# Late output: ScalarE scales q, a DMA adds p from DRAM, TensorE turns the sum one unit later

**Profile.** The page is one execution under the profiler, slowest core; times in us unless marked ns, Lnnn a source line. Parts: engine busy times, 40 slices in busy tenths (PEclk is TensorE's granted clock), DMA queues, the critical chain, the costliest instruction groups (busy, mean ns, idle before and its releaser), DMA issues.

```text
span 6630.7 us, 108223 instructions
## 1 busy us (share of the span) xinstructions
PE 5047.4 (76%) x35320; PEld 4635.9 (70%) x35320; DVE 5429.1 (82%) x6453; ACT 4779.8 (72%) x5203; POOL 1760.3 (27%) x1201
## 2 busy tenths in 40 slices
PE   6968887688858888588867888588876877466643
PEld 5757776688848888578857888588866777466642
DVE  1349998699968999699987999699997999599961
ACT  0118887588858888488866888488876888588851
POOL 0022222422233222322214222322214222333310
PEclk9989999899979999799989999799988999788865
DMA  3635554577756777477756777477765666455556
GB/s 115 196 123 169 177 176 150 163 241 245 246 166 204 248 248 241 134 250 249 248 181 195 249 251 242 134 240 251 247 196 176 220 222 223 131 187 180 183 184 228
DMA packets 874519, 1344.72 MB, mean 203 GB/s; under 512 B 38704, under 2 KB 694096, under 8 KB 857936
## 3 DMA queue, kind: packets, MB, share of 16 engines
q1 hardware_dynamic: 837456, 1208.16, 53.2%
q0 software_dynamic: 36864, 134.23, 10.7%
HBM read 671.16 MB, written 536.87 MB: 182 GB/s over the span
## 4 chain that ended last, share of the span: by engine, by line
PE 31%; ACT 18%; DMA 17%; issue 16%; DVE 14%; POOL 3%; SPq 1%; DVEq 0%; ACTq 0%; POOLq 0%
PE even L530 12%; DMA xa<-in_x_dram 7%; DMA x1t<-logs 6%; PE h_ps L511 5%; PE g_ps L488 4%; ACT logs L706 3%; PE odd L530 2%; PE even L532 2%; ACT logs L735 2%; DMA hr<-h_scratch 2%; DVE ut L1013 2%; DMA qd<-q_scratch 2%; PE g_ps L489 2%; ACT logs L722 2%; ACT odd L706 2%
## 5 line engine op out<-in xcount | busy, mean ns | idle before, releaser
L530 PE MATMUL even<-band,t 128*128 128x128 f32 x12288 | 1891.2, 286 | 470.5 <-ACT logs L706 313.2
L530 PEld LDWEIGHTS even<-band,t 128*128 128x128 f32 x12288 | 1660.9, 201 | 525.0 <-issue 448.9
L387 POOL TENSOR_TENSOR t<-t 128x1024 f32<-128x1024 f32 (+3 forms) x800 | 1339.6, 1686 | 1157.6 <-DVE logs L997 1114.6
L706 ACT ACTIVATE logs<-even,col 128x1024 f32<-128x1024 f32 x512 | 571.0, 1115 | 945.5 <-PE even L530 944.8
L511 PE MATMUL h_ps<-mix,xt 128*128 128x256 f32 x4096 | 994.2, 386 | 183.3 <-ACT xt L693 182.6
L428 POOL DMA_DIRECT2D x1t<-logs x256 | 226.4, 884 | 2933.4 <-DVE ut L1013 2863.6
L511 PEld LDWEIGHTS h_ps<-mix,xt 128*128 128x128 f32 x4096 | 737.5, 190 | 313.6 <-ACT xt L693 233.3
L488 PE MATMUL g_ps<-xa 128*128 128x257 f32 x2048 | 652.5, 401 | 259.5 <-DMA xa<-in_x_dram 259.4
L532 PE MATMUL even<-band,t 128*128 128x128 f32 x4096 | 791.9, 275 | 0.0
L892 DVE CUSTOM_DVE_ANT_0 h_out<-h_ps,shift,mx 128x512 f32<-128x512 f32 x512 | 382.9, 748 | 361.3 <-PE h_ps L511 356.7
L532 PEld LDWEIGHTS even<-band,t 128*128 128x128 f32 x4096 | 621.9, 192 | 0.0
(11 more groups left out here) (184 smaller groups left out, 10311.4 us busy)
## 6 DMA issues: line engine op xcount, KB each, us to landing
xa<-in_x_dram SPq DMA_DIRECT2D x256, 512.0 KB, 4.6
xb<-in_x_dram SPq DMA_DIRECT2D x256, 512.0 KB, 5.5
h_scratch<-h_out SPq DMA_DIRECT2D x128, 1024.0 KB, 7.0
hr<-h_scratch SPq DMA_DIRECT2D x256, 512.0 KB, 6.4
q_scratch<-ut SPq DMA_DIRECT2D x256, 512.0 KB, 2.7
x1t<-logs POOLq DMA_DIRECT2D x256, 512.0 KB, 5.1
p_scratch<-x1t SPq DMA_DIRECT2D x256, 512.0 KB, 3.1
pd<-p_scratch SPq DMA_DIRECT2D x256, 512.0 KB, 6.0
```

The lines of the kernel that those rows point to most:

```text
L387: ins = g.tensor_tensor(dst[:, hf, d:d + n, :], src[:, hf, d:d + n, :], src[:, hf, e:e + n, :], ALU.add)
L530: ins = t.matmul(o, src[:, hf, at, :], band[:, which, :], start=True, stop=(which < 3))
L706: a.activation(dst, src[:, :], ACT.Ln, bias=col[:, EPSR:EPSR + 1]).then_inc(log_ready[which], 1)
```

**Timings so far.**

- time, median of 3 runs: 6612.71 us (6608.85 to 6625.27)
- profiled execution: its time: 6632.39 us
- profiled execution: span: 6630.7 us
- TensorE (PE) busy: 5047.4 us (76%)
- VectorE (DVE) busy: 5429.1 us (82%)
- ScalarE (ACT) busy: 4779.8 us (72%)
- GpSimd (POOL) busy: 1760.3 us (27%)
- moved by DMA: 1344.72 MB, mean 203 GB/s
- TensorE's granted clock, mean of the span: 0.909 of full speed

**Reference program.**

```python
x = x + L0(gn(x), gamma)             # channel Gram matrix, softmax, mixing of channels
# layer 1, on h = the result above; gn() and min/max are over a whole image
xn = gn(h)
z = (xn - xn.min()) / (xn.max() - xn.min() + EPS)
log_m = stack([log(box_sum(z, k) + EPS) for k in (2, 4, 8, 16)])
alphas = (log_m * lr_c).sum(scales) / (lr_c ** 2).sum()
excite = sigmoid(relu(alphas.mean((1, 2)) @ w1 + b1) @ w2 + b2)   # needs all of an image
sim = (a * b).sum(-1) / (norm(a) * norm(b) + EPS)                 # a, b from log_m, alphas
y = sim * sigmoid(alpha_norm) + (1 - sim) * z * excite
out = h + xn + y
```

**Change tried.**

- The loads of a unit (`xa`, `xb`, `qd`) are issued by SyncE one unit ahead, before the stores of q and p of the unit at hand.
- In Cs, `ut` is written by one activation with scale and bias (`x1t` and its activation are gone). VectorE's last step writes q into `logs[3]`, and the accumulating DMA makes p in `ut`. ScalarE waits for both stores before it overwrites `logs[3]`, as before `ut`.
- In Ds, p is no longer loaded on its own, and VectorE's `p_plus_q` is gone. ScalarE scales q in place with a bias (`scale_q`), then GpSimd issues a DMA that adds p from DRAM to it (`add_p`). TensorE and ScalarE turn and copy the sum in the next unit. `qd` has four buffers in place of two.
- ScalarE begins a stage that has Ds only once `NE` of the image is ready; VectorE has a few more operations on columns between two stages.

```diff
@@ SyncE @@
             def store_pq(unit, n, hf):
                 sp.wait_ge(tail_done, unit + 1)
                 apart()
-                sp.dma_start(q_dram[unit], ut[:, hf, :]).then_inc(pq_stored[hf], 16)
-                sp.wait_ge(x1_summed[hf], 16 * (n + 1))
+                sp.dma_start(q_dram[unit], logs[:, hf, 3, :]).then_inc(pq_stored[hf], 16)
+                sp.wait_ge(p_summed[hf], 16 * (n + 1))
                 apart()
-                sp.dma_start(p_dram[unit], x1t[:, hf, :]).then_inc(pq_stored[hf], 16)
+                sp.dma_start(p_dram[unit], ut[:, hf, :]).then_inc(pq_stored[hf], 16)
...
                 if Ds:
...
-                    sp.wait_ge(o_filled, 2 * ud)
+
+                    sp.wait_ge(o_filled, 2 * ud + 2)
                     apart()
-                    sp.dma_start(pd[:, hf, :], p_dram[ud]).then_inc(pq_loaded[hf], 16)
-                    sp.dma_start(qd[:, hf, :], q_dram[ud]).then_inc(pq_loaded[hf], 16)
+                    sp.dma_start(qd[:, 2 * k + hf, :], q_dram[ud]).then_inc(q_loaded[2 * k + hf], 16)
...
-                if Ds and hf == 0 and not began:
+                if Ds and hf == 1 and not began:
+
                     sp.wait_ge(o_copied, 4 * nd + 1)
                     apart()
                     sp.dma_start(out_chunk[nd - 1], o_sb[:, 1 - k, :, :]).then_inc(o_stored[1 - k], 16)
+
+                if hf == 0:
+                    loads(s, i, k, 1, A, Bs, Ds)
+                elif k == 0:
+                    loads(s, i, 1, 0, A, Bs, Ds)
+                elif not last:
+                    loads(s, i + 1, 0, 0, A, Bs, Ds)
                 if Cs and not began:
                     store_pq(u - 2, nC - 1, hf)
@@ GpSimd @@
+            def add_p(unit, at):
+
+                pool.wait_ge(q_scaled, unit + 1)
+                apart()
+                g.dma_start(qd[:, at, :], p_dram[unit], accum_op=ALU.add).then_inc(sum_ready[at], 16)
...
+                            if Cs and not begin and not (last and k == 1 and hf == 1):
+                                half_chunk(i, k, hf)
+                            if Ds:
+                                add_p(u - 32, 2 * k + hf)
+                            if Cs and not begin:
+                                sum_p(u - 1, 1 - hf)
@@ TensorE @@
                 if d == 0:
-                    pe.wait_ge(sum_ready, unit + 1)
+                    pe.wait_ge(sum_ready[at], 16 * (i + 1))
...
-                if Ds:
-                    turn_back(2 * nd + hf, hf, 0)
+                if Ds and not first:
+                    turn_back(2 * nd + hf - 1, *behind(8 * (s - 3) + i, k, hf), 0)
@@ ScalarE @@
-                a.activation(ut[:, hf, :], odd[:, :], ACT.Identity, bias=col[:, NEGMIN:NEGMIN + 1]).then_inc(ut_ready, 1)
-                a.activation(x1t[:, hf, :], odd[:, :], ACT.Identity, bias=col[:, XK + hf:XK + hf + 1],
-                             scale=col[:, XS + hf:XS + hf + 1]).then_inc(x1_ready, 1)
-
-            def square_contrasts(unit, hf, steps):
+                a.activation(ut[:, hf, :], odd[:, :], ACT.Identity, bias=col[:, XK + hf:XK + hf + 1],
+                             scale=col[:, XS + hf:XS + hf + 1]).then_inc(ut_ready, 1)
+
+            def scale_q(i, k, hf):
+
+                at = 2 * k + hf
+                act.wait_ge(q_loaded[at], 16 * (i + 1))
+                a.activation(qd[:, at, :], qd[:, at, :], ACT.Identity, bias=col[:, KD + hf:KD + hf + 1],
+                             scale=col[:, NE + hf:NE + hf + 1]).then_inc(q_scaled, 1)
...
+                if Ds:
+                    scale_q(8 * (s - 3) + i, k, hf)
                 if tail:
-                    offset_and_x1(u - 1, nC if hf == 1 else nC - 1, 1 - hf)
+                    offset(u - 1, nC if hf == 1 else nC - 1, 1 - hf)
...
+                if Ds:
+                    act.wait_ge(gate_ready, s - 2)
@@ VectorE @@
-            def p_plus_q(n, unit, hf):
-                dve.wait_ge(pq_loaded[hf], 32 * (n + 1))
-                d.scalar_tensor_tensor(pd[:, hf, :], qd[:, hf, :], cols(NE)[:, hf:hf + 1], pd[:, hf, :],
-                                       ALU.mult, ALU.add).then_inc(sum_ready, 1)
...
-                d.scalar_tensor_tensor(ut[:, hf, :], logs[:, hf, 3, :], -1.0, ut[:, hf, :], ALU.add, ALU.mult).then_inc(tail_done, 1)
+                d.scalar_tensor_tensor(logs[:, hf, 3, :], logs[:, hf, 3, :], -1.0, ut[:, hf, :], ALU.add, ALU.mult
+                                       ).then_inc(tail_done, 1)
```

More of the change, by code:

```diff
@@ L47 @@
 ACT_PAIR, ACT_IMAGE = 24, 196
-DVE_MIN_PAIR, DVE_PAIR, DVE_IMAGE = 4, 32, 374
+DVE_MIN_PAIR, DVE_PAIR, DVE_IMAGE = 4, 32, 377
 class Count:
@@ L142, in mk_conv_preact @@
         (SUM, SQ, MEAN, VAR, RS, TMP, NMEAN, WGT, NMAX, ESUM, GR, DSM, MU, M2, M1, V1, R1, RI, NSP) = range(0, 38, 2)
-        GAM, INVP, EPSR, NEG2, MNP, RNG, INV, NEGMIN = 38, 39, 40, 41, 45, 46, 47, 48
-        XS, XK, GS, GB, NE, ACC, TACC = 49, 51, 53, 55, 57, 59, 61
+        GAM, FREE, EPSR, NEG2, MNP, RNG, INV, NEGMIN = 38, 39, 40, 41, 45, 46, 47, 48
+        XS, XK, GS, GB, NE, ACC, KD = 49, 51, 53, 55, 57, 59, 61
+        late = sb("late", [128, 6])
+        IV, KX, IVP = (slice(k, k + 2) for k in (0, 2, 4))
         cst = sb("cst", [128, 4])
@@ L186, in mk_conv_preact @@
         tail_done = sem("tail_done")
-        x1_summed = [sem("x1_summed0"), sem("x1_summed1")]
+        p_summed = [sem("p_summed0"), sem("p_summed1")]
         pq_stored = [sem("pq_stored0"), sem("pq_stored1")]
-        pq_loaded = [sem("pq_loaded0"), sem("pq_loaded1")]
-        sum_ready = sem("sum_ready")
+        q_loaded = [sem(f"q_loaded{j}") for j in range(4)]
+        q_scaled = sem("q_scaled")
+        sum_ready = [sem(f"sum_ready{j}") for j in range(4)]
         o_filled = sem("o_filled")
@@ L213, in mk_conv_preact, with behind @@
         block = ctx.enter_context(nc.Block())
+        def behind(i, k, hf):
+            at = 2 * k + hf
+            return (i, at - 1) if at else (i - 1, 3)
         def images(loop, turn):
@@ L248, in store_pq, with loads @@
                 apart()
-                sp.dma_start(q_dram[unit], ut[:, hf, :]).then_inc(pq_stored[hf], 16)
-                sp.wait_ge(x1_summed[hf], 16 * (n + 1))
+                sp.dma_start(q_dram[unit], logs[:, hf, 3, :]).then_inc(pq_stored[hf], 16)
+                sp.wait_ge(p_summed[hf], 16 * (n + 1))
                 apart()
-                sp.dma_start(p_dram[unit], x1t[:, hf, :]).then_inc(pq_stored[hf], 16)
-            def half_chunk(s, i, k, hf, A, Bs, Cs, Ds, first, last):
+                sp.dma_start(p_dram[unit], ut[:, hf, :]).then_inc(pq_stored[hf], 16)
+            def loads(s, i, k, hf, A, Bs, Ds):
                 n = 16 * s + 2 * i + k
-                nb, nC, nd = n - 16, n - 32, n - 48
-                u, ud = 2 * nC + hf, 2 * nd + hf
-                began = first and k == 0
+                nb, nd = n - 16, n - 48
+                ud = 2 * nd + hf
                 if A:
@@ L268, in half_chunk @@
                 if Ds:
[L269 to L272, removed]
-                    sp.wait_ge(o_filled, 2 * ud)
-                    apart()
-                    sp.dma_start(pd[:, hf, :], p_dram[ud]).then_inc(pq_loaded[hf], 16)
-                    sp.dma_start(qd[:, hf, :], q_dram[ud]).then_inc(pq_loaded[hf], 16)
+                    sp.wait_ge(o_filled, 2 * ud + 2)
+                    apart()
+                    sp.dma_start(qd[:, 2 * k + hf, :], q_dram[ud]).then_inc(q_loaded[2 * k + hf], 16)
+            def half_chunk(s, i, k, hf, A, Bs, Cs, Ds, first, last):
+                n = 16 * s + 2 * i + k
+                nb, nC, nd = n - 16, n - 32, n - 48
+                u = 2 * nC + hf
+                began = first and k == 0
                 if Cs and not (began and hf == 0) and not (last and (k, hf) != (0, 0)):
@@ L308, in turn @@
                             load_rows(first + m, 1 - m, hf)
+                if Ds:
+                    for p in pq_stored:
+                        sp.wait_ge(p, 32 * CHUNKS * (s - 2))
+                        apart()
+                loads(s, 0, 0, 0, A, Bs, Ds)
                 def pair(i, first, last):
@@ L422, in more_row_sums, with sum_p @@
                 add_rows(t8, t4, hf, k, 4)
-            def sum_x1(unit, hf):
+            def add_p(unit, at):
+                pool.wait_ge(q_scaled, unit + 1)
+                apart()
+                g.dma_start(qd[:, at, :], p_dram[unit], accum_op=ALU.add).then_inc(sum_ready[at], 16)
+            def sum_p(unit, hf):
                 pool.wait_ge(tail_done, unit + 1)
                 apart()
-                g.dma_start(x1t[:, hf, :], logs[:, hf, 4, :], accum_op=ALU.add).then_inc(x1_summed[hf], 16)
+                g.dma_start(ut[:, hf, :], logs[:, hf, 4, :], accum_op=ALU.add).then_inc(p_summed[hf], 16)
             def turn(s, A, Bs, Cs, Ds):
@@ L444, in turn, with half_chunk, pair @@
                             more_row_sums(1 - m, hf, 34 * image + 2 * m + hf + 1)
[L446 to L463, removed]
```

(67 more changed lines are left out.)

33 lines of the change are left out of this document (19 added, 14 removed).

**After the run.** Change in run time: -1.6%.

The changed kernel takes 6515.98 us, the median of four runs (6503.55 to 6520.55), and the kernel before 6618.86 us in runs beside it. The ratio is 0.9843, with a 95% interval of 0.9822 to 0.9863: faster by 1.6%, 103 us.

What follows compares the result with a forecast made beforehand. VectorE's work, then SyncE's order of loads and stores, bound the kernel before; ScalarE becomes the bound after. Gains of 204 us and overheads of 20 give 6613 - 204 + 20 = 6429 us, 8 times in 10 between 6340 and 6540.

Steps and rivals of the forecast that it cites:

- Stage 2: Stage without p_plus_q: goes from 20.8 to about 19.6 us a unit, bound by ScalarE and VectorE alike, for 38 us.
- ScalarE would be the next bound: Stages with all four passes: 18.5 us busy plus 1.72 idle, say 20.4 us a unit; five stages give 128 us.
- 0.87 had been the estimate: DMA share: the accumulating queue's extra 1.3 us a unit lift it from 0.78 to some 0.87, close to full.
- Stages 8 and 9: The two stages before the last: may give 0.6 us a unit, 38 us together.
- The last stage: Bound by its loads, it stays about as it is.
- Overheads of 20 us between stages: Sum turned back behind the last unit, wait for NE, longer column work: some 3 us an image, 20 in all.
- The strongest way to a slower kernel: ScalarE waits for slow accumulating DMA and stores before overwriting ut and logs: unit 21.7 us, time 6700 us; slower 0.06.

Runs made afterwards that it cites:

- the late output alone: Changed kernel with the loads of xa and xb put back to the start of their own unit, behind the store of p: 6631.86 us, ratio 1.0.

**Why the forecast was right, and where its terms were not.**

The forecast was 6430 us with a range of 6340 to 6540, faster. The kernel took 6515.98 us, ratio 0.9843 (0.9822 to 0.9863): inside the range and the right way, with 103 us gained where 183 were forecast.

**The main cause.** Before the change two bounds lay side by side in a unit of the stages with all four passes: VectorE's work, 20.2 us of a unit of 21.1, and SyncE's order, which put the load of xa behind the store of p and made TensorE wait. Each alone is worth little. With the loads issued one unit ahead and nothing else changed the kernel took 6560.92 us (ratio 0.9903), and stages 3 to 7 went from 21.09 to 20.83 us a unit, VectorE busy for 96% of them. With VectorE relieved, as in the changed kernel, and the loads of xa and xb left behind the store it took 6631.86 us (ratio 1.0), at 20.78 us a unit. Together they give 20.31 us: 121 us over five stages, more than the 40 and 47 us of the two by themselves. Stage 2, which had no work of VectorE to lose, gained 42 us with the loads ahead alone, 45 us in the changed kernel, and lost 12 us with xa late, which stays unexplained.

**That ScalarE would be the next bound: right.** The forecast was 18.5 us of work and 1.72 us of waiting for the second box sum, 20.4 us a unit, and 128 us for five stages. Measured were 20.31 us and 121 us. With 0.43 us of ScalarE's scaling left out, the unit fell by 0.35 us. Of its 62 us without work in stage 5, 56 us are waits for the box sum. DMA at a share of 0.83 (0.87 had been the estimate) did not bind: with the adding left out the share was 0.77 and the five stages took 3144.7 us against 3147.4.

**Stage 2: right in size.** 38 us forecast, 45 measured. It was said to become bound by ScalarE and VectorE alike; VectorE alone is near its limit there, busy for 587 of 596 us, ScalarE for 512.

**Stages 8 and 9, "0.6 us a unit, 38 us together": wrong.** They got longer, by 9.8 and 2.6 us. The forecast gave this term without a working and left out TensorE's clock. The clock was down in the kernel before too, 0.95 of full speed, but there VectorE, busy for 623 of 649 us, was close to its limit:

```profile
5028.00:5677.00 649.00, 513.13 (x3720) 481.37 (x3720) 622.74 (x679) 566.68 (x615) 173.04 (x119) 0.95 0.67 217
```

In stage 8 pass A is gone and TensorE has idle pieces; in it the granted clock was 0.93 of full speed, that is, it fell to the lower of its two levels, 1.2 GHz, again and again, where the full stages (0.99 to 1.00) stand at 2.4 GHz. Ahead of such a fall TensorE was busy for 5.53 of 8 us, at the upper level (changed kernel: stretch, its us, busy us of the engines, clock, DMA share, GB/s):

```profile
core 0: us, PE busy (x) PEld busy (x) DVE busy (x) ACT busy (x) POOL busy (x), PEclk, DMA share, GB/s
5007.00:5015.00 8.00, 5.53 (x40) 5.03 (x40) 7.73 (x9) 7.93 (x10) 4.53 (x4) 1.00 0.47 107
5015.00:5023.00 8.00, 6.74 (x35) 6.77 (x36) 6.31 (x8) 4.55 (x7) 0.86 (x1) 0.57 1.01 361
```

The timeline in the last of these stretches (start us, us, engine; idle before):

```profile
5016.26 3.75 PE L561 MATMUL even<-band,t 128*128 128x128 f32 x16 [3.02 <-ACT logs L741]
...
5020.05 1.11 ACT L741 ACTIVATE logs<-even,col 128x1024 f32<-128x1024 f32 x1 [3.45 <-PE even L561]
```

The box sum took 3.75 us, and ScalarE waited 3.45 us for it; in a full stage these are 2.02 and 1.72 us. Feeding TensorE with matmuls that nobody needs kept the upper clock and brought stage 8 from 658.9 to 628.9 us. So the clock accounts for all that stage 8 takes beyond a full stage, and with it held the stage is 20 us shorter than before the change, 0.65 us a unit: the forecast's 0.6 us was the size without the clock. In the Trainium skill, "TensorE: Matmul & The Clock Gate", section "What's actually happening", the lower clock is the default and activity releases it. By that rule less work for TensorE can make a stage longer, and the trace agrees, with 629 us for the fuller stage 7 and 659 us for stage 8. Stage 9 had a clock of 0.86 (same columns), as before the change:

```profile
5602.00:6221.00 619.00, 412.99 (x2996) 399.95 (x2994) 541.26 (x492) 540.05 (x553) 217.54 (x155) 0.86 0.63 177
```

There the extra matmuls cost more than the clock gave back (633.7 us against 618.8), and what binds stage 9 stays open.

**The last stage, "bound by its loads, stays about as it is": wrong.** It got 28.8 us longer. Each pair of units waits for the one before it through a chain of steps, and the change put a longer step into that chain. In the kernel before, its large link was a load of q of 6.9 us, beside which p's load ran (start us, us, what):

```profile
6453.98 6.83 DMA qd<-q_scratch
6460.83 1.30 DVE pd L907
...
6467.20 6.94 DMA qd<-q_scratch
```

The chain of the changed kernel over a pair of units:

```profile
6304.15 1.24 ACT qd L755
...
6306.09 9.52 DMA qd<-p_scratch
...
6315.78 1.12 PE o_ps L579 x4
...
6317.58 1.13 PE o_ps L579 x4
...
6319.22 1.24 ACT qd L755
```

Scaling, adding DMA, turn, copy, turn, copy, and the next scaling: 15.1 us for two units, 13.3 us before. The DMA of 9.5 us is the large link. With p written over q in place of added to it the stage shrank by 12.4 us, to 268.0 us, so adding is 12 of the 29 us; loading q earlier gave 0.1 us. The 16 us that remain fit the chain's longer way but were not taken apart, and the link's length is not fixed. The middle of the stage, before, changed, and with p written over q:

```profile
6439.00:6613.00 174.00, 58.07 (x209) 37.34 (x210) 33.40 (x26) 31.29 (x53) 0.00 (x0) 0.50 0.68 235
```

```profile
6289.50:6485.00 195.50, 57.78 (x208) 37.05 (x207) 0.00 (x0) 61.62 (x79) 22.43 (x26) 0.50 0.84 209
```

```profile
6287.90:6472.80 184.90, 57.79 (x208) 37.06 (x208) 0.00 (x0) 61.66 (x79) 13.78 (x26) 0.50 0.68 221
```

The DMA engines are busy for 0.84 of it, before for 0.68; without the adding they are back at 0.68, and the stage is still 16 us longer than before. With half of the scaling left out, which takes 0.43 us off each scaling in the chain, the end did not get shorter but 7.2 us longer (287.6 us), and the adding DMA took 10.3 us to land:

```profile
6244.03 10.28 DMA qd<-p_scratch
```

So the length of that link moves with what runs beside it; what holds it at 9.5 us stays open. With xa loaded late, which has the late output too, it was as long (280.9 us), and with the loads ahead alone as short as before (250.4 us): it belongs to the late output. The Trainium skill, "DMA: Bandwidth & Descriptors", section "SWDGE vs HWDGE vs iDMA", says that only GpSimd can issue a DMA that accumulates. The trace shows the added transfers in GpSimd's queue, whose bytes doubled from 134.23 to 268.47 MB; no run here issued them from another engine.

**Overheads of 20 us between stages: not there.** Those stretches take 712.4 us, before 712.6: the extra work on columns and the last sum turned back did not lengthen them.

**The sum.** The terms of the forecast add up to 184 us, and the two profiled executions lie 129 us apart (their medians 103). Of these 55 us, stages 8 and 9 are 50 (38 gained in the forecast, 12 lost in the trace), the last stage 29, and stages 3 to 7 are 7; the overheads pay back 20, stage 2 pays back 7 and the time ahead of it 4. Part of this is luck: had the overheads of 20 us come as forecast, the time would have been about 6536 us, near the end of the range.

**The strongest way to a slower kernel** (ScalarE kept waiting by the stores at a high DMA share) did not come about. The transfers did get slower: xa lands 8.4 us after its issue, before 4.6, but with its load issued one unit ahead TensorE waits 62 us for it in the whole run, where it waited 259.

**What to carry to other kernels.**

When busy time says that one engine bounds a stage, look for a wait that recurs in each unit beside it: taking away one of two bounds of nearly the same height brought 40 and 47 us of the 121 us that both bring, and a trial of the late output alone (ratio 1.0) would have thrown it away. Forecast stages of different make-up apart, the last and emptiest ones above all: where the other work is gone, a longer chain has nothing left to hide behind, and TensorE may have too little to do to hold its clock. Then work that nobody needs can be faster than none, as in stage 8, or cost more than it gives, as in stage 9.

**What the runs showed of the hardware.**

- The adding DMA costs the 16 engines 2.9 us for 512 KB from DRAM, the same DMA without adding 1.6 us, by the same queue and with the same packets.
- 0.43 us less work a unit for ScalarE shortened stage 8 by 26.6 us, 0.86 us a unit, as its granted clock went from 0.93 to 0.97 (one run). Where the clock was not held, a small saving on another engine was worth twice its length here.
- In the last stage the same saving came with a longer end, 287.6 us in place of 280.4: the adding DMA took 10.3 us to land in place of 9.5. A shorter step in a chain of DMAs is not always a shorter chain.
- Matmuls without a use, 42 us more busy time for TensorE in stage 8 (561.5 us against 519.5), held the clock at 1.00 and made that stage 30 us shorter; in stage 9, with 68 us more (481.0 against 413.0), the clock rose from 0.86 to 0.92 and the stage got 15 us longer.
